# Causal attention: the two narrowest quads of tiles of each half weighed in one batch

## The diff under test

`narrow` picks the quads that are 256 and 128 columns wide, the last two of each half. TensorE leaves out the weighing of the 256 column quad at its own place in the program and does it directly ahead of the weighing of the 128 column quad, two ticks later. Both quads share one quad's room in `pT`: the first is kept in columns 0 to 255 of the four tile buffers, the second in columns 384 to 511. ScalarE's wait for a free room now counts rooms and not quads. The exponentials, the clearing of the future part and the order of everything else are as before.

```diff
--- before.py
+++ after.py
@@ -698,6 +698,30 @@
                 s, J, kc, j, q0 = unit(quad * GH)
                 return kc >= J * CPH
 
+            def narrow(quad):
+
+                s, J, kc, j, q0 = unit(quad * GH)
+                return q0 >= HALF - 2 * P
+
+            def weighed_with(quad):
+
+                return quad + 1 if narrow(quad) and narrow(quad + 1) and unit(quad * GH)[4] < unit(quad * GH + GH)[4] else quad
+
+            rooms, room_quads = [], []
+            for quad in range(LAST // 2):
+                if quad and weighed_with(quad - 1) == quad:
+                    rooms.append(rooms[-1])
+                else:
+                    rooms.append(len(room_quads))
+                    room_quads.append(quad)
+
+            def p_tile(u):
+
+                quad, i = divmod(u, GH)
+                s, J, kc, j, q0 = unit(u)
+                left = q0 if weighed_with(quad) != quad else 0
+                return rooms[quad] % 2 * GH + i, left
+
             def cuts_to(quad):
 
                 return sum(at_diagonal(n) for n in range(quad + 1))
@@ -773,7 +797,8 @@
                             s, J, kc, j, q0 = unit(u)
                             mid = (q0 + HALF) // 2
                             qs = slice(mid, HALF) if half else slice(q0, mid)
-                            ins = e.matmul(bank[2 + J][32 * j:32 * (j + 1), qs], vst[s % 2][:, kc, j, :], pT[:, u % NPB, qs],
+                            at, left = p_tile(u)
+                            ins = e.matmul(bank[2 + J][32 * j:32 * (j + 1), qs], vst[s % 2][:, kc, j, :], pT[:, at, qs.start - left:qs.stop - left],
                                            start=(kc == 0 and half == 0), stop=(kc == (J + 1) * CPH - 1 and half == 1),
                                            tile_position=(0, 32 * j), skip_group_check=True)
                             if half:
@@ -821,10 +846,14 @@
                                 e.wait_ge(s_vs, PRIME + (t - 3) // NP + 1)
                             if t - 3 == begins(half_of(t - 3)):
                                 bank_free(ahead_of["out", half_of(t - 3)])
-                            e.wait_ge(s_p, PRIME + (quad + 1) * GH)
-                            e.wait_ge(s_cut, PRIME + cuts_to(quad))
-                            weigh(quad, 0)
-                            weigh(quad, 1)
+                            if weighed_with(quad) == quad:
+                                e.wait_ge(s_p, PRIME + (quad + 1) * GH)
+                                e.wait_ge(s_cut, PRIME + cuts_to(quad))
+                                if quad and weighed_with(quad - 1) == quad:
+                                    weigh(quad - 1, 0)
+                                    weigh(quad - 1, 1)
+                                weigh(quad, 0)
+                                weigh(quad, 1)
                         if t - 3 in ends:
                             H = ends[t - 3]
                             e.wait_ge(s_oev, PRIME + H + 1)
@@ -903,9 +932,11 @@
                             for u in (2 * t, 2 * t + 1):
                                 q0 = unit(u)[4]
                                 e.wait_ge(s_st, PRIME + u + 1)
-                                if u >= NPB:
-                                    e.wait_ge(s_pv, PRIME + (u // GH - 1) * GH)
-                                e.activation(pT[:, u % NPB, q0:HALF], bank[place_of[u]][:, q0:HALF], ACT.Exp, scale=scale).then_inc(s_p, 1)
+                                at, left = p_tile(u)
+                                if rooms[u // GH] >= 2:
+                                    e.wait_ge(s_pv, PRIME + room_quads[rooms[u // GH] - 1] * GH)
+                                e.activation(pT[:, at, q0 - left:HALF - left], bank[place_of[u]][:, q0:HALF], ACT.Exp, scale=scale
+                                             ).then_inc(s_p, 1)
                         if t - 1 in ends:
                             H = ends[t - 1]
                             e.wait_ge(s_pv, PRIME + 2 * begins(H + 1))
@@ -953,7 +984,8 @@
                             quad = t // 2 - 1
                             q0 = unit(quad * GH)[4]
                             e.wait_ge(s_p, PRIME + (quad + 1) * GH)
-                            tiles = pT[:, quad * GH % NPB:quad * GH % NPB + GH, q0:q0 + P]
+                            at, left = p_tile(quad * GH)
+                            tiles = pT[:, at:at + GH, q0 - left:q0 - left + P]
                             e.affine_select(out=tiles, in_=tiles, compare_op=ALU.is_ge, fill=0.0, base=0,
                                             pattern=[[0, GH], [1, P]], channel_multiplier=-1).then_inc(s_cut, 1)
                         if t + LEAD + 1 in ends:
```

## What the kernel has to compute

```python
def attn_a(x):            # causal, 16 heads of 8 columns, rotary part of 32 columns shared by the heads
    c_kv = x @ W_kv_down
    k = (c_kv @ W_k_up).reshape(4, 1024, 16, 8)
    v = (c_kv @ W_v_up).reshape(4, 1024, 16, 8)
    q = (x @ W_q).reshape(4, 1024, 16, 8)
    k_rope, q_rope = rotary(c_kv @ W_k_rope), rotary(x @ W_q_rope)
    scores = einsum('bqhd,bkhd->bhqk', q, k) + einsum('bqr,bkr->bqk', q_rope, k_rope)[:, None]
    scores = where(future, -inf, scores / sqrt(8 + 32))
    w = softmax(scores)
    return einsum('bhqk,bkhd->bqhd', w, v).reshape(4, 1024, 128) @ W_o

x = x + attn_a(layernorm(x))      # the change acts in here
x = x + ffn(layernorm(x))         # 8 experts, each takes its best 257 tokens
x = x + attn_b(layernorm(x))      # not causal
x = x + ffn(layernorm(x))
```

## Where the time went without the edit

| what | before |
|---|---|
| median of three runs | 1859.75 us |
| the profiled execution, its own time | 1860.66 us |
| its span | 1858.9 us |
| TensorE matmuls busy, whole span | 1678.4 us (90%) |
| VectorE busy, whole span | 1415.3 us (76%) |
| ScalarE busy, whole span | 1144.2 us (62%) |
| L776 (weighing) matmuls, busy | 165.8 us in 3072 |
| L755 (tiles' scores) matmuls, busy | 292.3 us in 768 |
| 130 to 600 us: TensorE's weight loads for L755 waited for ScalarE (L908) | 51.2 us, 142 times |
| 130 to 600 us: VectorE (L842) waited for TensorE's scores (L762) | 89.9 us, 145 times |
| 130 to 600 us: TensorE's weight loads for L762 waited for VectorE (L842) | 13.1 us, 36 times |

### One profiled run, no edit

How to read it: one execution, slowest core, us unless ns; L and a number is a source line. 1 busy time by engine, 2 the same in 40 slices (tenths; PEclk the granted TensorE clock), 3 DMA queues, 4 the chain that set the end, 5 groups by cost and what they waited for, 6 DMA issues and landing times. The chain is left out here.

```text
span 1858.9 us, 40365 instructions
## 1 busy us (share of the span) xinstructions
PE 1678.4 (90%) x14549; PEld 868.4 (47%) x14549; DVE 1415.3 (76%) x3608; ACT 1144.2 (62%) x2320; POOL 629.2 (34%) x939
## 2 busy tenths in 40 slices
PE   6799999999999889899559999999999999887995
PEld 2356666666655556575322222222233333355662
DVE  6777777777788756632679999999989999767431
ACT  3446666666666554233338999999988888743221
POOL 2322122231122248686430000001510234168883
PEclk9779999999999999889769999999999999899887
DMA  5643754553643016232330000000020000054324
GB/s 173 174 89 59 133 97 85 99 102 65 109 87 76 6 50 143 36 62 34 89 127 15 23 19 19 20 31 24 19 64 19 31 19 2 13 138 58 66 43 85
DMA packets 108007, 120.93 MB, mean 65 GB/s; under 512 B 14360, under 2 KB 72960, under 8 KB 107808
## 3 DMA queue, kind: packets, MB, share of 16 engines
q1 hardware_dynamic: 82784, 100.16, 22.7%
q0 software_dynamic: 24192, 17.38, 6.8%
q10 hardware_dynamic: 832, 0.81, 0.2%
HBM read 81.71 MB, written 35.65 MB: 63 GB/s over the span
## 5 line engine op out<-in xcount | busy, mean ns | idle before, releaser
L1307 DVE TENSOR_REDUCE mx<-wide 128x2 f32<-128x1024 f32 x512 | 597.9, 1219 | 20.9 <-PE wide L1194 13.2
L1350 ACT ACTIVATE pT<-bank 128x512 f32<-128x512 f32 x1024 | 555.8, 596 | 82.1 <-PE bank L1187 68.3
L908 ACT ACTIVATE pT<-bank 128x512 f32<-128x512 f32 (+3 forms) x768 | 341.0, 493 | 229.3 <-PE bank L755 219.9
L842 DVE CUSTOM_DVE_ANT_0 wide<-wide,cs 128x128 f32<-128x128 f32 (+7 forms) x512 | 378.6, 781 | 109.1 <-PE wide L762 103.5
L1187 PE MATMUL bank<-q_st,k_st 51*128 51x512 bf16 x1024 | 330.9, 390 | 10.5 <-ACT pT L1350 2.7
L1194 PE MATMUL wide<-k_st,q_st 48*128 48x512 bf16 x1024 | 311.0, 398 | 16.8 <-DVE mx L1307 14.1
L1203 PE MATMUL bank<-pT,vst 128*32 128x256 f32 x4096 | 325.1, 396 | 0.0
L755 PE MATMUL bank<-q_st,k_st 122*128 122x512 f32 (+3 forms) x768 | 292.3, 391 | 8.0 <-ACT pT L908 6.1
L762 PE MATMUL wide<-k_st,q_st 120*128 120x512 f32 (+3 forms) x768 | 272.4, 375 | 22.2 <-DVE mx L842 14.9
L2087 POOL DMA_INDIRECT acc_rows<-yg,idx x128 | 201.9, 1577 | 62.4 <-issue 34.7
L957 POOL TENSOR_SCALAR_AFFINE_SELECT pT<-pT 128x512 f32<-128x512 f32 x128 | 81.3, 636 | 325.4 <-ACT pT L908 325.4
(11 more groups left out here) (359 smaller groups left out, 1941.3 us busy)
## 6 DMA issues: line engine op xcount, KB each, us to landing
q_st<-rope_split SPq DMA_DIRECT2D x60, 256.0 KB
k_st<-rope_split SPq DMA_DIRECT2D x60, 256.0 KB
qk_split<-parts SPq DMA_DIRECT2D x8, 1024.0 KB
q_st<-qk_split SPq DMA_DIRECT2D x96, 64.0 KB
k_st<-qk_split SPq DMA_DIRECT2D x96, 64.0 KB
qk_parts<-parts SPq DMA_DIRECT2D x8, 768.0 KB, 4.6
acc_rows<-x_sb SPq DMA_DIRECT2D x4, 1024.0 KB, 9.2
x_sb<-acc_rows SPq DMA_DIRECT2D x8, 512.0 KB, 4.0
```

Of the source, the lines that this page charges most:

```text
L842: return e.tensor_tensor_reduce(seen, seen, future[:, T - width:T], 1.0, LEAST, ALU.add, ALU.max, mx[score_at(w)[0] % 2][:, at:at + 1])
L908: e.activation(pT[:, u % NPB, q0:HALF], bank[place_of[u]][:, q0:HALF], ACT.Exp, scale=scale).then_inc(s_p, 1)
L1307: e.tensor_reduce(mx[G % 2][:, kh, pair:GH:2, c], wide[w % 2][:, :].rearrange("p (r k) -> p r k", r=2), AX.X, ALU.max).then_inc(s_sf, 1)
L1350: e.activation(pT[:, u % NPB, :], bank[place_of[u]][:, :], ACT.Exp, scale=scale).then_inc(s_p, 1)
```

## A guess before measuring

TensorE was taken to bound the causal stage; about 0.25 us saved per merge over 32 halves gave 8 us, other effects mostly cancelling. Forecast 1851.5 us, 8 times in 10 between 1845.5 and 1857.5.

## On the chip

New time over old: 1.0041, so close to no change.

The changed kernel takes 1868.81 us (median of 12 runs, 1861.53 to 1870.91) against 1860.02 us for the kernel before (13 runs, 1856.54 to 1862.27). The ratio is 1.0041, with a 95% interval of 1.0031 to 1.0052: it is slower by 0.41%, 8.8 us between the medians, where 1851.5 us had been forecast.

The account below looks back on a forecast made before the run.

Parts of the forecast that it names:

- The step that failed: Causal stage: TensorE, busy 98.37 of 100 us, bounds it, so work leaving its sequence comes off the end, 8 us.
- VectorE as a next limit: Crowded stretch at each half's end: VectorE, which feeds the row maxima, can become the next limit; not sized separately.
- this loss cancel against a gain: Half ends: ScalarE's earlier first tile against the longer batch's delay of the output copy and VectorE's limit; mostly cancelling.
- The fixed cost of a batch: TensorE's weighing of narrow quads: some 0.15 us of each batch doesn't depend on its columns, so one merge saves it.
- the 0.10 us behind each batch: First score matmul behind each batch: 0.50 us against 0.40 for one further on, saved once per merge.
- ScalarE getting the next half's first tile sooner: Start of the next half: without the 0.57 us batch ahead of it, the first tile reaches ScalarE some 0.5 us sooner.
- The wait of 0.48 us for ScalarE to free a bank: TensorE, said to be three and a half tiles after the next half's first: part of this wait can go.
- The rival that the prediction gave: Longer batch without scores starves VectorE, TensorE waits for maxima: 0.2 us net loss in 32 halves, 1866 us; slower, chance 0.07.
- the longer batch delays ScalarE's copy of the output: Half's end: merged batch of about 0.78 us replaces 0.36, so the copy comes no earlier by more than the fixed part.

Follow-up runs that it names:

- run 27: Not a run: "run" is a verb here; VectorE's row maxima are worked out 27 ticks of two tiles ahead. No kernel or measured time belongs to it.

## Afterwards

### Why the prediction was wrong

**What the change really did.** The causal attention goes in 16 steps of two halves. Each half ends with a quad of 256 and a quad of 128 columns. Their weighings, the first batch (0.57 us) and the last (0.36 us), stood apart; the change does the first directly ahead of the last. Around these narrow quads the causal stage has another limit than elsewhere. A narrow tile is cheap for TensorE (its matmul takes some 0.22 us), while VectorE's row maxima, which run 27 ticks of two tiles ahead, are as wide as ever. There VectorE works through, and TensorE waits for it to give back the buffer of a row score. The first batch stood in this wait.

At the end of a step's second half, removing the batch put a wait of 0.56 us for VectorE in its place (3.88 us for the same work before, 3.89 after), and the batch that took over its columns grew from 0.36 to 0.79 us. At the end of the first half 0.21 of the 0.57 us came free (4.43 us before, 4.22 after), against the same growth. This is the main cause of the steady loss, 0.57 us a step. Two experiments show it. With VectorE's row maxima taken over half the scores in both kernels, the same change made the step 0.34 us shorter (32.21 to 31.87), where with full maxima it made it 0.57 longer (32.70 to 33.27). And with the first batch put one tick later than before, behind the wait, and the last batch short and apart, the step was 33.47 us.

**The step that failed** is the first one: TensorE is busy for 98.37 of 100 us, so what leaves its sequence should come off the end, 0.25 us a half and 8 us in all. The share is right and the conclusion isn't. The batch was counted in that share although it filled a wait; with it moved, the share is 95.35, and instead of 0.25 us less a half the step of two halves takes 0.57 us more. A busy share tells what an engine did, not what it would have had to wait for without it. VectorE's timeline of the kernel before showed the place, with no gap from 304.10 to about 306.1 us on both sides of the batch at 304.56. The prediction named VectorE as a next limit, but let this loss cancel against a gain, neither with a price, and gave a slower kernel a chance of 0.07.

**The fixed cost of a batch** was sized by two batches, 0.15 us, and measured 0.14: 0.57 and 0.36 us apart, 0.79 together. With the 0.10 us behind each batch that was to be 0.25 us a half; with half maxima 0.24 us came off at the end of the first half, and 0.10 at that of the second, where TensorE still waited 0.41 us for VectorE. So the term was about right where nothing else limits TensorE, though the 0.24 may hold some of what ScalarE's earlier start gave; with full maxima nothing of it was gained. The Trainium skill, in "TensorEngine Tiling (Array Packing)", section "Key Properties", says that changing the tiling mode drains TensorE; the 0.14 us per batch saved agrees with it, though it doesn't tell the drain from other fixed costs.

**ScalarE getting the next half's first tile sooner** did come about (0.24 us idle before it, where it had been 1.01), and was lost at once: the second tile's scores stand behind the blocked row score, and ScalarE then sat idle for 0.64 us. The wait of 0.48 us for ScalarE to free a bank, of which the prediction hoped to gain a part, is ahead of the seventh tile, 3.5 us after the first, and not three and a half tiles later; such waits came to 51.2 us before and 53.0 after.

**The rival that the prediction gave** at 1866 us had VectorE starved by the longer batch. The time was near, the order the other way round: TensorE reached VectorE's stretch early and waited there. That the longer batch delays ScalarE's copy of the output is true, 10.5 us of waits, and isn't what costs: with the batches apart the copy waited for nothing and the step was longer still, 33.47 us. That the measured 1868.8 us lies near 1866 doesn't speak for the rival, as 6.0 of the profiled run's 10.0 us were lost in steps 12 to 14, which it didn't have.

**The clock was not in the prediction.** In steps 12 to 14 (of 0 to 15) TensorE also waits for VectorE's routing work, 0.57 and 0.35 us at the start of step 12. In the changed kernel's profiled run TensorE's clock fell to 1.2 GHz at the start of each of the three steps, and the merged batch took 1.51 us and not 0.87; in that of the kernel before it didn't fall there. Four tile matmuls issued again at the start of each of these steps kept the clock at 2.4 GHz and made the three steps 5.1 us shorter (118.8 to 113.7); the medians moved by 3.5 us, from 1868.8 to 1865.3. With the second tile's scores put ahead of the blocked row score the clock fell in step 12 alone, and the first quad took 5.39 us there and 4.47 in steps 13 and 14. The Trainium skill, in "TensorE: Matmul & The Clock Gate", section "What's actually happening", says that the gate follows how busy the engine has lately been. The traces agree in direction: busy for 4.40, 4.60 and 4.41 of 6 us ahead of the three falls, and for 4.57, 4.80 and 4.92 at the same places of the kernel before. The differences are small, and with the first batch one tick later than before the clock didn't fall (4.99 of 6 us), so it isn't shown that taking work out there always brings a fall.

**What stays open.** The profiled runs are 10.0 us apart: 2.6 us up to step 12, 6.0 in steps 12 to 14, 1.4 behind them, 1.2 of that in step 15. Steps 1 to 8 lost 4.5 us, as the steady loss has it; the first step gained 0.7, and steps 9 to 11 gave 1.1 us back, nearly all in step 9, where the clock stood at half for 6.8 us before (from 442.4) and for 3.4 after (from 445.4). The medians are 8.8 us apart. The mean clocks of the runs (0.9391 in 23 before, 0.9382 in 12 of the changed kernel) leave at most some 2 us of that to the clock, by estimate, and what the average run loses beyond the steady steps isn't settled. Behind the causal attention the clock varies from trace to trace, and the time of that untouched part with it: 1189.4 us before, 1189.6 changed, 1185.2 with the batches apart, 1182.2 with the tile ahead. So medians that differ by a few us, without the step times, say little of this change.

### What to carry to other kernels

Before taking work out of the busiest engine, look at the stretch and not at the share: if another engine runs there without a gap and the busiest one is released by it just before or behind the work, that work may be free, and moving it to a stretch where the busiest engine sets the pace makes it count. Here a batch of 0.57 us was free in one place and added 0.43 us in the other. The test is cheap: halve the other engine's work in both kernels and see whether the sign turns. And where TensorE already waits, look at its granted clock before and after: here it fell in three such places, and matmuls that kept it up made those three steps 5.1 us shorter in the profiled runs.

### What the runs showed of the hardware

- With 0.57 us of column tiled matmuls moved away from a stretch with waits of 0.3 to 0.6 us for VectorE, the granted clock fell from 1.00 to 0.55 (mean of the next 3.6 us) in the profiled run. Matmuls issued only to repeat a result kept it at 1.00 and shortened the kernel by 2.4 to 3.5 us.
- Two batches on 32 column tiles of 0.57 and 0.36 us take 0.79 us back to back. In the kernel before, the first full width matmul behind a batch takes 0.50 us (305.13) where one further on takes 0.40 (305.71).
- In the steady stretch, steps 1 to 7, a step of 32.70 us repeats to within 0.04 us in one trace and from one run to another (32.72 us with the shared room alone), where the medians' intervals are some 2 us wide to each side.
